# One routing pipeline rearranged: later second norm, masks by TensorE, slope from a relu on ScalarE, weights split early, less between the two stages

## What was changed

- The leaky slope: ScalarE forms a scaled relu of the scores from PSUM, VectorE adds it to the scores and takes the row maximum in one instruction. The mask is added by a TensorE matmul (identity by mask, bf16) that starts the sum in PSUM.
- The row maximum is negated by halves, so the first half of the exponentials has a wait of its own.
- Mean and variance are put together from the raw statistics for eight graphs at a time, as part of the root chain; the separate aggregation instructions are gone.
- The second norm and the logits of octet i-2 stand at the head of iteration i, the choice runs beside the roots, ranks and places are those of octet i-3 (19 iterations instead of 18 from -3 on), and attention's last product is done an iteration earlier. Running expert counts come out of the rank matmuls. GpSimd writes the ids.
- The weights are split in iterations 0 to 3 instead of at the end, and their loads stand ahead of most loads of x.
- The last octet's scatter is issued in the first stage's block. Seven of the fourteen zero tails are written during the first tiles of the second stage.

```diff
+        def zero_tail(sp, l, e):
+            rows, width = ((firsts_dram, R1), (seconds_dram, R2))[l]
+            base = (e - l) * CAP
+            row = sp.value_load(tails[0:1, l, e:e + 1], min_val=base, max_val=base + TOKENS)
+            sp.dma_start(rows[bass.ds(row, TILE), :].rearrange("(c p) r -> p c r", p=P),
+                         zeros[:, :, 0:width]).then_inc(tails_zero[l], 16)
...
                     pe.wait_ge(u_read, 2 * j + h - 1)
-                nc.tensor.matmul(ps_u[h][:], a2rep[:], xnT[:, half(h), :], start=True, stop=False)
+                nc.tensor.matmul(ps_u[h][:], identb[:], mask[:].unsqueeze(1).to_broadcast([P, HALF, P]),
+                                 start=True, stop=False)
+                nc.tensor.matmul(ps_u[h][:], a2rep[:], xnT[:, half(h), :], start=False, stop=False)
                 for b in graphs(h):
                     last = nc.tensor.matmul(ps_u[h][:, b % HALF, :], xnT[:, b, :], a1rep[:],
...
+            def act_relu(act, j, h):
+                act.wait_ge(u_ps, 2 * j + h + 1)
+                if j >= 1:
+                    act.wait_ge(u_read, 2 * j + h - 1)
+                nc.scalar.activation(um[:, half(h), :], ps_u[h][:], ACT.Relu,
+                                     scale=(1.0 - SLOPE) / SLOPE).then_inc(relu_ok, 1)
...
+            def pool_ids(pool, j):
+                if j >= NS:
+                    pool.wait_ge(scattered[j % NS], 16 * OCT * (j // NS))
+                nc.gpsimd.iota(stage[j % NS][:, :, ID:ID + 1].bitcast(I32), pattern=[[N, OCT], [1, 1]], base=j * OCT * N,
+                               channel_multiplier=1).then_inc(id_ok, 1)
+
             def pool_scatter(pool, j):
+                pool.wait_ge(id_ok, j + 1)
                 pool.wait_ge(slots_ok, j + 1)
                 scatter_rows(j % NS)
...
                 for h in range(2):
-                    dve.wait_ge(u_ps, 2 * j + h + 1)
-                    for b in graphs(h):
-                        last = nc.vector.tensor_tensor_reduce(out=um[:, b, :], in0=ps_u[h][:, b % HALF, :],
-                                                              in1=mask[:], scale=1.0, scalar=LOWEST, op0=ALU.add,
-                                                              op1=ALU.max, accum_out=top[:, b:b + 1])
-                    last.then_inc(u_read, 1)
-                dve.wait_ge(u_read, 2 * j + 2)
-
-
-                chain.mark(nc.vector.tensor_scalar(ntop[:], top[:], -1.0, None, ALU.mult))
-                for h in range(2):
+                    dve.wait_ge(relu_ok, 2 * j + h + 1)
                     if j >= 1:
                         dve.wait_ge(prT_ps, 2 * j + h - 1)
-                    nc.vector.scalar_tensor_tensor(ex[:, half(h), :], um[:, half(h), :], SLOPE, um[:, half(h), :],
-                                                   ALU.mult, ALU.max).then_inc(e_ok, 1)
-                    if h == 0:
-                        chain.follow()
-                        nc.vector.scalar_tensor_tensor(nbig[:], ntop[:], SLOPE, ntop[:],
-                                                       ALU.mult, ALU.min).then_inc(nbig_ok, 1)
+                    for b in graphs(h):
+                        last = nc.vector.tensor_tensor_reduce(out=ex[:, b, :], in0=ps_u[h][:, b % HALF, :],
+                                                              in1=um[:, b, :], scale=1.0, scalar=LOWEST, op0=ALU.add,
+                                                              op1=ALU.max, accum_out=top[:, b:b + 1])
+                        if b == HALF + 1:
+                            dve_biggest(dve, j, 0)
+                    last.then_inc(u_read, 1)
+                dve_biggest(dve, j, 1)
+
+            def dve_biggest(dve, j, h):
+                dve.wait_ge(u_read, 2 * j + h + 1)
+                nc.vector.tensor_scalar(nbig[:, half(h)], top[:, half(h)], -1.0, None,
+                                        ALU.mult).then_inc(nbig_ok, 1)
...
-
-            def dve_moments2(dve, j):
-                chain = Chain(dve, moment2_step)
+                        if b % HALF == HALF - 1:
+                            last.then_inc(h_read, 1)
+                        yield True
+                dve.sem_clear(moment2_step)
                 for h in range(2):
                     dve.wait_ge(h_read, 2 * j + h + 1)
                     for b in graphs(h):
-                        chain.mark(nc.vector.bn_stats(bn2[:, b, :], x1_of(j, b)))
-                for b in range(OCT):
-                    dve.wait_ge(moment2_step, b + 1)
-                    last = nc.vector.bn_aggr(mv2[:, b, :], bn2[:, b, :])
-                chain.mark(last)
+                        last = nc.vector.bn_stats(bn[r][:, 1, b, :], x1_of(j, b))
+                        if b == OCT - 1:
+                            last.then_inc(moment2_step, 1)
+                        yield True
...
             def dve_moments1(dve, j, r):
-                chain = Chain(dve, moment1_step)
                 dve.wait_ge(tok_in[j % TOKR], 16 * (j // TOKR + 1))
                 for b in range(OCT):
-                    chain.mark(nc.vector.bn_stats(bn[:, b, :], tok_of(j, b)))
+                    ins = nc.vector.bn_stats(bn[r][:, 0, b, :], tok_of(j, b))
+                    if b == OCT - 1:
+                        ins.then_inc(moment1_step, 1)
                     yield True
-                for b in range(OCT):
-                    dve.wait_ge(moment1_step, b + 1)
-                    last = nc.vector.bn_aggr(mv[r][:, b, :], bn[:, b, :])
-                    if b < OCT - 1:
-                        yield True
-                chain.mark(last)
...
             def dve_place(dve, j):
                 r = j % NS
                 chain = Chain(dve, place_step)
-                nc.vector.tensor_copy(stage[r][:, :, ID].bitcast(I32), ids[:, j * OCT:(j + 1) * OCT])
-                yield True
-                nc.vector.tensor_tensor(lower[:, 0, :], picks[:, 0, :], picks[:, 1, :], ALU.is_gt)
-                yield True
-                chain.mark(nc.vector.tensor_tensor(lower[:, 1, :], picks[:, 0, :], picks[:, 1, :], ALU.is_lt))
-                yield True
-
                 dve.wait_ge(egap_ok, j + 1)
                 chain.mark(nc.vector.tensor_scalar(share[:], egap[:], 1.0, None, ALU.add))
                 yield True
                 chain.follow()
-                chain.mark(nc.vector.reciprocal(first[:], share[:]))
-                yield True
-                chain.follow()
-                chain.mark(nc.vector.tensor_tensor(other[:], egap[:], first[:], ALU.mult))
-                yield True
-                chain.mark(nc.vector.tensor_tensor(split[:], lower[:], first[:].unsqueeze(1).to_broadcast([P, 2, OCT]),
+                chain.mark(nc.vector.reciprocal(stage[r][:, :, SLOT2 + 1:WB + 1:WB - SLOT2 - 1], share[:]))
+                yield True
+                dve.wait_ge(rank_ps, j + 1)
+                nc.vector.tensor_tensor(place[:], rank_m[:, 0:2 * OCT * E].rearrange("p (b l) -> p b l", l=2 * E),
+                                        base[:].rearrange("p l e -> p (l e)").unsqueeze(1).to_broadcast([P, OCT, 2 * E]),
+                                        ALU.add).then_inc(place_ok, 1)
+                yield True
+                dve.wait_ge(place_ok, j + 1)
+                nc.vector.tensor_tensor(base[:].rearrange("p l e -> p (l e)"), base[:].rearrange("p l e -> p (l e)"),
+                                        rank_m[:, 2 * OCT * E:], ALU.add).then_inc(rank_read, 1)
+                yield True
+                chain.mark(nc.vector.tensor_tensor(chosen[:], hot[:, 0:OCT].rearrange("p b l e -> p b (l e)"), place[:],
                                                    ALU.mult))
-                yield True
-                chain.follow()
-                nc.vector.tensor_tensor(stage[r][:, :, SLOT2 + 1], split[:, 0, :], other[:], ALU.max)
-                yield True
-                chain.mark(nc.vector.tensor_tensor(stage[r][:, :, WB], split[:, 1, :], other[:], ALU.max))
-                yield True
-                dve.wait_ge(rank_ps, j + 1)
-                nc.vector.tensor_tensor(place[:], rank_m.rearrange("p (b l) -> p b l", l=2 * E),
-                                        region[:].rearrange("p l e -> p (l e)").unsqueeze(1).to_broadcast([P, OCT, 2 * E]),
-                                        ALU.add).then_inc(rank_read, 1)
-                yield True
-                dve.wait_ge(rank_read, j + 1)
-                chain.mark(nc.vector.tensor_tensor(chosen[:], hot[:].rearrange("p b l e -> p b (l e)"), place[:],
-                                                   ALU.mult))
-                yield True
-                chain.mark(nc.vector.tensor_reduce(new[:], hot[:].rearrange("p b l e -> p l e b"), AX.X, ALU.add))
                 yield True
                 chain.follow()
                 with nc.allow_low_precision(reason="one term of each sum is not zero, a whole number below 2^24"):
...
```

(172 more changed lines are left out.)

278 lines of the change are left out of this document (133 added, 145 removed).

## The program it belongs to

```python
def attention(x, adj, W, a):                  # x [128, 128, 128]
    Wh = layernorm(x) @ W
    e = (Wh @ a1)[:, :, None] + (Wh @ a2)[:, None, :]
    e = where(e >= 0, e, 0.2 * e)
    e = where(adj == 0, -inf, e)
    return softmax(e, -1) @ Wh
x = x + attention(x, adj, W, a)
logits = layernorm(x) @ Wr + br               # Wr [128, 8]
top_p, top_idx = top_k(softmax(logits), 2)
weights = top_p / top_p.sum(-1)
xn = layernorm(layernorm(x))                  # the expert layer has a norm of its own
y[e] = gelu((xn * g[e] + b[e]) @ W1[e] + b1[e]) @ W2[e] + b2[e]      # W1 [8, 128, 512]
x = x + sum over the two chosen experts of weights * y
```

## Baseline

| | before |
|---|---|
| median of 3 runs | 879.99 us (876.14 to 880.48) |
| the profiled execution's own time | 876.57 us |
| its span | 874.8 us |
| mean granted TensorE clock | 0.934 |
| busy: TensorE matmul, VectorE, ScalarE, GpSimd | 723.1, 704.4, 576.5, 435.2 us |
| first instruction of VectorE for two successive octets | at 69.31 and 86.06 us |
| VectorE, 40 to 240 us | 190.87 us busy of 200 |
| ScalarE, 40 to 240 us | 145.24 us busy of 200 |
| TensorE matmul, 480 to 740 us | 257.83 us busy of 260 |
| end of the last VectorE instruction of the first stage | at 328.9 us |

### Its profile

One profiled execution on the slowest core, in us unless ns is written; L12 is line 12 of the kernel. 1 busy time (PEld: TensorE's weight loads), 2 busy tenths in 40 slices (PEclk: granted clock), 3 DMA queues, 4 the chain that ended last, 5 costly groups with the idle time before them and its releaser, 6 DMA issues.

```text
span 874.8 us, 19477 instructions
## 1 busy us (share of the span) xinstructions
PE 723.1 (83%) x4114; PEld 601.6 (69%) x4114; DVE 704.4 (81%) x2835; ACT 576.5 (66%) x1220; POOL 435.2 (50%) x447
## 2 busy tenths in 40 slices
PE   2887877787785460799999999999999999999990
PEld 1666766676675460588888888877888888888870
DVE  5689999999999890488888888877788878878870
ACT  2677767766775220577777777777777777777760
POOL 0004543453454613055655656666666657666663
PEclk9999999999997555799999999999999999999995
DMA  8612232421121286455674776788666556455320
GB/s 209 201 38 74 98 123 74 135 75 61 51 82 66 80 265 215 126 161 178 224 232 163 229 253 187 252 273 285 216 221 207 173 165 218 130 183 154 113 70 17
DMA packets 98785, 137.29 MB, mean 157 GB/s; under 512 B 11349, under 2 KB 79503, under 8 KB 98720
## 3 DMA queue, kind: packets, MB, share of 16 engines
q1 hardware_dynamic: 78944, 93.60, 34.6%
q0 software_dynamic: 18304, 42.39, 13.7%
q10 hardware_dynamic: 1472, 0.60, 0.3%
HBM read 53.19 MB, written 55.57 MB: 124 GB/s over the span
## 4 chain that ended last, share of the span: by engine, by line
PE 44%; issue 4%; SPq 4%; DMA 3%; POOL 3%; DVE 3%; ACT 1%; ACTq 0%; POOLq 0%; DVEq 0%
PE ps_l L1123 19%; PE ps_l L1135 18%; PE ps_x L1112 3%; PE ps_y L1144 3%; POOL out L1210 1%; SPq L1240 1%; DMA xs<-first_rows 1%; DVE hs L1192 1%; DMA second_rows<-xs 1%; SPq L1239 1%; POOL first_rows L111 1%; SPq L106 1%; DVE xs L1202 1%; DVE hs L1184 1%; DMA xs<-second_rows 1%
## 5 line engine op out<-in xcount | busy, mean ns | idle before, releaser
L1123 PE MATMUL ps_l<-xT,w1c 128*128 128x512 f32 x912 | 244.3, 403 | 2.1 <-DVE xT L1177 1.5
L111 POOL DMA_INDIRECT first_rows<-stage x128 | 126.3, 987 | 218.9 <-DVE stage L772 155.7
L1135 PE MATMUL ps_l<-hs,w2c 128*128 128x512 f32 x912 | 229.3, 400 | 0.0
L1192 DVE TENSOR_TENSOR hs<-hf,hs 128x512 fp32r<-128x512 f32 x304 | 211.0, 700 | 10.3 <-ACT hs L1164 2.2
L1216 POOL DMA_INDIRECT second_rows<-xs x152 | 152.7, 1005 | 121.2 <-DVE xs L1202 84.3
L1157 ACT ACTIVATE hf<-ps_l,bias 128x512 f32<-128x512 f32 x304 | 195.1, 689 | 21.8 <-DVE hs L1192 10.5
L1210 POOL DMA_INDIRECT out<-xs x152 | 154.2, 1015 | 87.8 <-DVE xs L1202 48.9
L1123 PEld LDWEIGHTS ps_l<-xT,w1c 128*128 128x128 f32 x912 | 166.9, 190 | 36.1 <-issue 2.9
L1135 PEld LDWEIGHTS ps_l<-hs,w2c 128*128 128x128 f32 x912 | 166.0, 189 | 32.6
L1184 DVE CAST hs<-hf 128x512 fp32r<-128x512 f32 x152 | 78.6, 517 | 76.7 <-ACT hf L1157 74.2
L1170 ACT ACTIVATE yT<-ps_l,bias 128x512 f32<-128x512 f32 x76 | 52.4, 690 | 99.9 <-PE ps_l L1135 99.9
(11 more groups left out here) (157 smaller groups left out, 999.2 us busy)
## 6 DMA issues: line engine op xcount, KB each, us to landing
xs<-first_rows SPq DMA_DIRECT2D x38, 520.0 KB, 4.0
xs<-second_rows SPq DMA_DIRECT2D x38, 516.0 KB, 3.9
w1c<-w1s SPq DMA_DIRECT2D x31, 512.0 KB
w2c<-w2s SPq DMA_DIRECT2D x31, 512.0 KB, 3.0
tok<-in_x SPq DMA_DIRECT2D x15, 512.0 KB, 5.0
first_rows<-zeros SPq DMA_DIRECT2D x8, 520.0 KB, 4.3
second_rows<-zeros SPq DMA_DIRECT2D x8, 516.0 KB, 5.7
second_rows<-xs POOLq DMA_INDIRECT x152
```

Source lines behind the costliest of these rows:

```text
L111: nc.gpsimd.indirect_dma_start(out=firsts_dram, out_offset=bass.IndirectOffsetOnAxis(ap=stage[r][:, b, SLOT1:SLOT1 + 1].bitcast(I32), axis=0),
L1123: last = nc.tensor.matmul(ps_l1[c][:], w1c[r][:, a, c * P:(c + 1) * P], xT[r][:, b, :], start=(n == 0), stop=(n == 2))
L1135: last = nc.tensor.matmul(ps_l2[:], w2c[r][:, a, c * D:(c + 1) * D], hs[r][:, b, c, :], start=(c == 0 and n == 0), stop=(c == HC - 1 and n ...
L1192: nc.vector.tensor_tensor(hs[q % 2][:, 1, c, :], hf[c][:], hs[q % 2][:, 0, c, :].bitcast(F32), ALU.subtract).then_inc(low_ok, 1)
```

## Measured

The kernel now needs 3.6% less time.

The changed kernel takes 847.56 us (845.07 to 849.87, 4 runs) against 879.59 us; the ratio is 0.9642, 95% interval 0.9603 to 0.9681. Its profiled span is 844.8 us, 30.0 us shorter than the one of before. Of the runs in this document one, which took 857.79 us at a lower granted clock than its siblings, was in a slow state and is left out of the comparisons.

What follows compares the result with a forecast made beforehand. The prediction took VectorE to bound the steady octets, with ScalarE next, and TensorE the experts. Terms of -33, +10, -5, +3 and -25 us sum to -50 from 880: 830 us, range 812 to 852.

Steps and rivals of the forecast that it cites:

- the further pipeline iteration: First stage: the change's one more iteration of the pipeline was forecast to cost +3 us.
- Steady octets: First stage: VectorE relieved to 13.7 us, ScalarE next at 13.6; an octet takes 14.2 us instead of 16.75.
- The number of octets that gain: First stage: about 13 steady octets each gain 2.5 us, -33 us together.
- The splits: Weight splits moved into iterations 0 to 3: +10 us there, -5 us at the end, where VectorE is rid of them.
- The gap: Between the stages, plan's start to the experts' first product: 44.3 us falls to about 20, -25 us.
- The experts: Second stage: bound by TensorE, it hardly changes.
- The strongest way to the other side: First stage's new order leaves an octet at 19 us, 16 octets cost 37 us, kernel about 900; chance of slower 0.04.

## Review

### Why the prediction was right in its outcome and too hopeful in its sum

The forecast was 830 us (812 to 852); measured were 847.56. What made the kernel faster is what was named: VectorE was relieved in the steady octets, and the gap between the stages (from the plan of tiles to the first product of the experts) was cut. What the forecast missed is above all one term, the weight splits moved into the first iterations: their price was put at 10 us, and it was 21.3. With the splits, the bias matmuls (64 matmuls of one column that make the first layer's bias) and the copy of the vectors they need put back where they were, the kernel takes 827.87 us, so the move costs 19.7 us in all.

That kernel also lets the forecast's terms be measured one by one. Each line is a difference to the kernel before, in us of the profiled spans; the last line but one is the changed kernel less the one with the splits put back:

| | forecast | measured |
|---|---|---|
| 13 intervals from octet 1 to octet 14, splits put back | -33 | -32.4 |
| start to octet 1, splits put back | 0 | +1.1 |
| octet 14 to the plan, splits put back (the further pipeline iteration) | +3 | -3.3 |
| gap, splits put back | -25 | -18.3 |
| experts | 0 | +4.8 |
| the move of the splits | +10 - 5 | +18.1 |
| sum | -50 | -30.0 |

- **Steady octets: forecast 14.2 us instead of 16.75; right.** Measured 14.0, and 24.2 us less from octet 5 to octet 14. The forecast had VectorE at 13.7 us an octet and ScalarE as a nearly equal limit at 13.6, with some waiting between them. Measured were 13.87 us busy for VectorE, of 14.00, and 12.9 for ScalarE: VectorE alone is still the limit. With the slope put back on VectorE an octet takes 15.0 us, VectorE is busy for all but 0.1 of it, and the kernel takes 862.89 us, part of it with a lower clock later on. So the slope is worth 1.0 us an octet, less than the 1.4 us that its instructions had lasted; where the other 0.4 went is not shown. The other 1.7 us come from the aggregations, the smaller chains and the new order together; these were not tried apart.
- **The number of octets that gain: forecast 13; right but for the splits.** In the changed kernel only the nine intervals behind octet 5 gain at full size: octets 1 to 4 took 19.6, 20.3, 20.8 and 15.8 us, and octet 5 started 12.6 us later than before. With the splits put back it starts at 94.17 us, 8.7 us earlier than before, and all thirteen intervals together gain what was forecast (first line of the table). So the new order by itself does not fill slowly.
- **The splits: forecast +10 us early and -5 us late; measured +21.3 and -1.7.** Another -1.6 us lies in the octets between, which do no splits; why is not shown. Early, two things were left out. One is TensorE's clock. In the changed kernel it was granted 0.50 of its clock (1.2 GHz of 2.4) for 7 to 10 us in each of three successive iterations; its logits then take 3.42 us instead of 1.85. With the splits and bias matmuls put back the clock was full throughout this time, and each iteration had 1.44 us of idle time at most. With the splits alone early, TensorE waits 2.07 to 3.83 us for ScalarE ahead of each slow stretch. The Trainium skill, in "TensorE: Matmul & The Clock Gate", section "HAM oscillation — how this bites in real kernels", describes a loop whose waits bring the slow clock back in every turn. With the splits alone early the traces agree, with 3.39 us of idle time ahead of one stretch at 0.50; with the bias matmuls alone early they do not, for there the clock fell while TensorE was busy without a break. The other thing left out is the wait for the vectors: octet 1 starts 3.3 us later than with everything put back. Late, the saving was overrated: put back, the splits lengthen the gap from 24.52 to 25.74 us and the stretch before it by 0.4. The traces show why. In the changed kernel VectorE is done at 308.75 us and the first stage's block ends near 314, 5.4 us later, so that most of the 5.39 us of splits fits in between; the bias matmuls run beside the plan on a TensorE that has nothing else to do.
- **Which part of the move costs.** With the bias matmuls alone early, octet 6 starts at 120.79 us; with the splits alone early, at 128.91; with both, at 129.50; with neither, at 108.20. (The copy of the vectors stayed early in the first two; moved later by itself it brought octet 5 forward by 2.1 us and left the kernel's time the same.) The splits on ScalarE and VectorE account for the delay in the change by themselves. The bias matmuls would do 12.6 of the 21.3 us alone, but beside the splits they fill time in which TensorE would have waited. How much of the 21.3 us is ScalarE's added work and how much is the clock cannot be separated by these runs, since each brings the other. An estimate of the most that the clock can have cost: the three slow stretches last 27 us together; at full clock the same work takes half of that at the least, so no more than some 13.5 us of them are the clock's.
- **The gap: forecast 44.3 us down to 20; measured 44.05 to 24.52** (the forecast counts from an operation 0.3 us earlier). The direction and the cause are shown: with the second set of zero tails and the late scatter put back the gap is 43.3 us again and the kernel takes 863.66 us. By that trace the scatter is worth 11.6 us of it and the tails 7.2. The size was off because the plan and its rest (14 us, done at 308.7 us) were taken as what stays; what stays is the queue, with seven tails in 10.22 us and then three loads of weights, and the block ends only near 314 us.
- **The experts: forecast unchanged; measured 4.8 us longer.** The seven tails moved there share a queue with the loads of rows. The first product of the sixth tile waited 2.27 us for its rows and that of the seventh 1.38 us; before, neither waited. With these tails back in the gap the experts took 3.4 us less.

The strongest way to the other side, the new order leaving an octet at 19 us or more, did come about, but in the first octets only and by the splits: with these put back, octets 3 and 4 start at 65.66 and 80.00 us, 14.3 us apart.

### What to carry to other kernels

Work moved out of an end into a start is not free because the start looks thin: ask what the engines there wait for, and whether the place it left was bound by something else all along. Here the end was bound by a queue of DMAs; 14 us of matmuls and 5 us of splits put there cost 1.2 us, and at the start the same work cost 21. In a loop of three engines with nearly equal work, price an added wait of TensorE twice, once as time and once as the matmuls that then run at half clock, and don't take matmuls of one column for filling that keeps the clock up.

### What the runs showed of the hardware

- TensorE fell to half clock behind 32 one-column matmuls although it was busy throughout: with only these early they ran from 60.86 to 64.95 us, no idle time stood before or behind them, and the clock was 0.50 from about 64 until about 74 us. In the kernel with these matmuls moved to the end and the splits still early, idle times of 3.39 and of 2.07 us did the same. With both put back, idle times of 1.44 us left the clock full.
- One-column matmuls are not cheap: 32 of them, each with its weight load, took 3.63 us at full clock, and 64 took 13.81 us at half.
- The relu of 512 columns from PSUM took 0.60 us on ScalarE, against 0.68 us for the slope's instruction on VectorE.
- A scatter of the last octet's rows by GpSimd (eight indirect DMAs, one started every 1.3 us) held the first load of rows back by 11.6 us when it stood behind the block.
